# Second keys' worths moved from VectorE's one-hots into TensorE's products

## The chip, the cores and the metric

The kernel runs on one core of a Trainium2 chip. The metric is the device time of one execution in microseconds; for the kernel before, the median of three runs is 3012.89 us (3009.33 to 3015.94).

## The reference

The program is a small transformer tower over 8 sequences (b) of 512 tokens, width 64: a token embedding with neighbours, one causal attention, and a product-key memory with 8 heads. For the memory each token and head has two rows of 64 scores, one for each key set. Of each row the 16 best are taken; the 256 sums of a first and a second key are formed, and the 16 best sums select 16 rows of a table of 4096 rows for this head, weighted by a softmax:

```
scores, idx = top_k(sim, 16)                      # per key set
index = idx0[:, None] + 64 * idx1[None, :]
score = scores0[:, None] + scores1[None, :]
final_scores, pk_idx = top_k(score, 16)
final_scores = softmax(final_scores)
k = einsum(final_scores, keys_table[ind]);  v = einsum(final_scores, values_table[ind])
```

k and v feed a second causal attention with 8 heads, and its output, multiplied by Wo, is added to the tower.

## The kernel before

The eight heads are split. The last four ("gather heads") fetch their selected rows with indirect DMAs issued by GpSimd: an item is one tile of 128 tokens and one head, 16 DMAs (L487); ScalarE scales the 16 fetched rows (L901) and VectorE adds them (L1205). There are 128 items and three slots for rows, so GpSimd may run at most some two items ahead of ScalarE (its wait on `scaled`).

The first four ("dense heads") don't gather. Every one of the 4096 sums of a head is formed with bf16 products (L682, L697), exponentiated on ScalarE (L877), masked on VectorE by "is this pair among the chosen ones" (L1194), and multiplied by the whole table (L693). That is 1024 steps, 128 to a sequence. The mask needs, for each token, a "stair" of 128 numbers: 64 for the first keys and 64 for the second. A pair is chosen when the worth of its first key and that of its second key together exceed 16.5 (L1194). A second key's worth is a constant of its rank, 16 for the best down to 1 for the sixteenth; a first key's worth is counted from the chosen pairs (L1152).

The stair of a tile and head is built so, 4 per tile, 128 in all:

- VectorE compares key numbers with the 16 best of both key sets (L1162), which gives `hots`, 128 partitions x (2 x 64 keys) x 16 ranks in bf16, and multiplies it by `worth` (L1164), which holds 16 numbers for each key set.
- TensorE (L671) adds the 16 ranks up and turns the result round: 16 matmuls with a 128x128 slice of `hots` as the weights and the identity as the moving operand, all into one PSUM bank.
- ScalarE copies that bank to `stage` (L862, through the helper at L720), and from there it goes to DRAM and comes back as `tile` for the dense steps of the next sequence.

There are two `hots` buffers: the third and fourth one-hot of a tile wait until TensorE has finished with the first and second (L1158 to L1161).

Every engine runs the same order, worked out once at build time (`ORDER`, from `body_order`). For each sequence it interleaves the 128 dense steps, the 16 gather items (six beats each) of this sequence, the top-k stage of the next sequence ("top", with the `hots` steps in it), the front of the sequence after that, and the back (second attention) of the one before. Each engine plays its own part of each entry and waits on semaphores; the X banks (two), the L banks (three), and three `dprob` buffers are what couples neighbouring engines. GpSimd alone has no part in that order but its own list of indirect DMAs.

At the start VectorE waits for the weights and prepares constants: casts (L1209 to L1212, L1215) and `worth` of the second keys (L1214).

Of the kernel before, what the change touches and what calls it, by code (L numbers as in the profile page):

```python
# [5 lines left out]
BF16 = mybir.dt.bfloat16  # L6
# [3 lines left out]
ALU = mybir.AluOpType  # L10
ACT = mybir.ActivationFunctionType
AX = mybir.AxisListType

P = 128
# [3 lines left out]
DH = 4  # L18
GH = H - DH
NK = 64  # L20
TOPK = 16
# [15 lines left out]
HOTS = 2  # L37
# [179 lines left out]
def tower(nc, d, out):  # L217
    ctx = ExitStack()
    with ctx:
        def sb(name, shape, dt=F32):  # L220
            return ctx.enter_context(nc.sbuf_tensor(name, shape, dt))

        def sem(name):
            return ctx.enter_context(nc.semaphore(name))
# [4 lines left out]
        w = {n: sb(n, list(d[n].shape)) for n in CONST + K64 + ["wq_a", "wq_b", "keys"] }  # L229
# [39 lines left out]
        finx = [sb(f"finx{i}", [P, 2 * TOPK, NC], BF16) for i in range(2)]  # L269
        key_at = sb("key_at", [P, NK, TOPK], BF16)  # L270
        best16 = sb("best16", [P, 2, DH, TOPK], BF16)
        worth = sb("worth", [P, DH, 2, TOPK], BF16)
        fsum = sb("fsum", [P, 2, H])
        picked = sb("picked", [P, DH, NC])

        ident16 = sb("ident16", [P, P], BF16)
        spread = sb("spread", [P, 4, P], BF16)
        logs = sb("logs", [P, DH, 2, NK])
        rest = sb("rest", [P, DH, P])
        hots = [sb(f"hots{i}", [P, 2 * NK, TOPK], BF16) for i in range(HOTS)]  # L280
# [23 lines left out]
        at = Banks(banks, {n: sem("full_" + n) for n in names}, {n: sem("free_" + n) for n in names})  # L304
# [11 lines left out]
        fin_ready, fin_exp, hot_ready, idx_ready, wgt_ready = sem("fin_ready"), sem("fin_exp"), sem("hot_ready"), sem("idx_ready"), sem("wgt_ready")  # L316
# [174 lines left out]
        def _(pe):  # L491
            mm = nc.tensor.matmul

            def transposes(use, parts, width):
                at.wait_room(pe, *use)
                for t, a in enumerate(parts):
                    last = nc.tensor.transpose(at.bank(*use)[0:width, t * P:(t + 1) * P], a, w["ident"][:, :])  # L497
                last.then_inc(at.full(*use), 1)
# [161 lines left out]
            def top(b):  # L660
                for t in range(NT):
                    s, key = Steps(TOP), ("top", b, t)
                    yield from s.to("drop_b")
                    pe.wait_ge(logs_ready, b * NT + t + 1)
                    transposes((*key, "log"), [logs[:, hd, :, :].rearrange("p s k -> p (s k)") for hd in range(DH)], P)
                    for name, hd in STAIR_AT.items():
                        yield from s.to(name)
                        pe.wait_ge(hot_ready, (b * NT + t) * DH + hd + 1)
                        at.wait_room(pe, *key, "stair", hd)
                        for a in range(TOPK):  # L670
                            last = mm(at.bank(*key, "stair", hd)[:, 0:P], hots[hd % HOTS][:, :, a], ident16[:, :], start=(a == 0), stop=(a == TOPK - 1))  # L671
                        last.then_inc(at.full(*key, "stair", hd), 1)
                    yield from s.end()

# [35 lines left out]

            pe.wait_ge(weights_in, NW)
            play(front=front, top=top, back=back, dense=dense, gather=gather)

        @block.scalar
# [198 lines left out]
        def _(dve):  # L913
            V = nc.vector
            steps = [0]

            def mark(ins):
                steps[0] += 1
                ins.then_inc(vec, 1)
                return steps[0]  # L920
# [4 lines left out]
            def done(ins):  # L925
                wait(mark(ins))

            def over(a, n):
                return a.unsqueeze(len(a.shape)).to_broadcast(list(a.shape) + [n])
# [118 lines left out]
            def top(b):  # L1048
                for t in range(NT):
                    yield from top_tile(b, t)  # L1050

            def top_tile(b, t):
                k, key = b * NT + t, ("top", b, t)
# [56 lines left out]
                n = mark(V.tensor_scalar(bestf[:, H:LANES, :], besti[:, H:LANES, :], float(NK), None, ALU.mult))  # L1110
                yield 0
                for src, dst in ((best, cand), (bestf, candi)):
                    if src is bestf:
                        wait(n)
                    lo = 0
                    for a, na, nb in STAIR:
                        last = mark(V.tensor_tensor(
                            dst[:, :, lo:lo + na * nb].rearrange("p h (a b) -> p h a b", b=nb),
                            src[:, 0:H, a:a + na].unsqueeze(3).to_broadcast([P, H, na, nb]),
                            src[:, H:LANES, 0:nb].unsqueeze(2).to_broadcast([P, H, na, nb]), ALU.add))  # L1120
# [24 lines left out]
                n = mark(V.tensor_scalar(picked[:, :, :], cand[:, 0:DH, :], LOW, None, ALU.is_le))  # L1145
# [3 lines left out]
                lo = 0  # L1149
                for a, na, nb in STAIR:  # L1150
                    with nc.allow_low_precision(reason="counts up to 16"):
                        n = mark(V.tensor_reduce(worth[:, :, 0, a:a + na], picked[:, :, lo:lo + na * nb].rearrange("p h (a b) -> p h a b", b=nb), AX.X, ALU.add))  # L1152
                    lo += na * nb
                wait(n)
                yield 0
                for hd in range(DH):
                    hots4 = hots[hd % HOTS][:, :, :].rearrange("p (s k) a -> p s k a", s=2)
                    if hd >= HOTS:  # L1158
                        at.wait_full(dve, *key, "stair", hd - HOTS)
                    elif k:  # L1160
                        at.wait_full(dve, "top", (k - 1) // NT, (k - 1) % NT, "stair", DH - HOTS + hd)  # L1161
                    done(V.tensor_tensor(hots4, key_at[:, :, :].unsqueeze(1).to_broadcast([P, 2, NK, TOPK]),  # L1162
                                         best16[:, :, hd, :].unsqueeze(2).to_broadcast([P, 2, NK, TOPK]), ALU.is_equal))
                    V.tensor_tensor(hots4, hots4, worth[:, hd, :, :].unsqueeze(2).to_broadcast([P, 2, NK, TOPK]), ALU.mult).then_inc(hot_ready, 1)  # L1164
                    yield 0
                for h in range(DH, H, 2):
                    lane = hot[:, :, :].rearrange("p (h s) n -> p h s n", h=2)
# [7 lines left out]
                    lo = (h - DH) * TOPK  # L1175
# [34 lines left out]
            mark(V.tensor_copy(causal16[:, :], w["causal"]))  # L1210
            mark(V.tensor_copy(iota16[:, :], w["iota"][:, :]))
            mark(V.tensor_copy(key_at[:, :, :], over(w["iota"][:, :], TOPK)))  # L1212
            for hd in range(DH):
                mark(V.tensor_scalar(worth[:, hd, 1, :], w["iota"][:, 0:TOPK], -1.0, float(TOPK), ALU.mult, ALU.add))  # L1214
            n = mark(V.tensor_copy(spread[:, :, :].rearrange("p k n -> p (k n)"), w["spread"]))  # L1215
            wait(n)
            play(front=front, top=top, back=back, dense=dense, gather=gather)
# [63 lines left out]
```

## Time and profile before

| | |
|---|---|
| median of 3 runs | 3012.89 us |
| profiled execution, its time | 3008.98 us |
| its span in the trace | 3007.1 us |
| TensorE (PE) busy | 2362.3 us, 79% |
| VectorE (DVE) busy | 2566.4 us, 85% |
| ScalarE (ACT) busy | 1979.2 us, 66% |
| GpSimd (POOL) busy | 2078.5 us, 69% |
| mean granted TensorE clock | 0.919 of full speed |

Busy is the time in which an instruction ran on the engine. PE is TensorE's matmuls, PEld its weight loads, which overlap the matmuls. "idle before" an instruction is what the engine waited just before it, with what released it; "issue" means that it waited for nothing that the profile shows. The profiled execution took 3008.98 us, 3.9 us less than the median of the three runs.

### The profile page before, as it was taken

To read this page: it belongs to the slowest core of one execution; us is meant where nothing else is said; L and a number is where in the kernel's file an instruction comes from. 1 tells how busy PE (TensorE), PEld (TensorE's weight loads), DVE (VectorE), ACT (ScalarE), POOL (GpSimd) and SP (SyncE) were. 2 spreads that over 40 slices of the span, in tenths; PEclk is the share of its full clock that TensorE was granted. 3 is DMA by queue.
4 is the path that set the end of the run, shared out by engine and by line. 5 is a ranking of instruction groups with operands and counts; after the bars stand their busy time and mean duration, and the time that the engine had idled before them with its cause. 6 is when DMAs were issued, how large, how long until landed. Compare 5 with 4: busy or idle time off the path is not lost.

```text
span 3007.1 us, 44574 instructions
## 1 busy us (share of the span) xinstructions
PE 2362.3 (79%) x10848; PEld 1189.6 (40%) x10848; DVE 2566.4 (85%) x9185; ACT 1979.2 (66%) x5169; POOL 2078.5 (69%) x2084
## 2 busy tenths in 40 slices
PE   4543667787878888788877888789887888889897
PEld 2322333343433444334443444334443444444344
DVE  2798689988999999998999999998999999996542
ACT  1234546567866788568865688668775778777664
POOL 1077777777777777777777777777777777777600
PEclk7655789999999999999999999999999999999997
DMA  2022344444443444444443444444443444444521
GB/s 69 27 62 61 89 125 118 116 122 125 123 129 108 132 117 119 126 114 139 123 131 102 125 123 122 131 112 134 124 113 107 120 128 121 136 120 137 144 84 29
DMA packets 440337, 337.49 MB, mean 112 GB/s; under 512 B 184400, under 2 KB 402192, under 8 KB 440080
## 3 DMA queue, kind: packets, MB, share of 16 engines
q1 hardware_dynamic: 372176, 197.46, 22.9%
q0 software_dynamic: 66560, 136.45, 17.5%
q8 instruction: 91, 1.49, 0.2%
q14 instruction: 166, 1.36, 0.1%
q10 hardware_dynamic: 1344, 0.72, 0.1%
HBM read 299.84 MB, written 34.60 MB: 111 GB/s over the span
## 4 chain that ended last, share of the span: by engine, by line
PE 32%; DVE 31%; POOL 15%; issue 13%; ACT 8%; DMA 1%; SPq 0%; DVEq 0%; ACTq 0%; POOLq 0%
POOL rows L487 14%; PE acc L693 11%; DVE dprob L1194 6%; DVE kvo L1205 4%; PE L L682 4%; PE L L697 3%; DVE hots L1162 2%; ACT turned L901 2%; PE S L504 2%; PE X L497 2%; DVE besti L1062 2%; ACT dprob L877 2%; PE X L655 2%; DVE bestf L1174 2%; PE X L671 2%
## 5 line engine op out<-in xcount | busy, mean ns | idle before, releaser
L487 POOL DMA_INDIRECT rows<-in_table,idx x2048 | 2047.8, 1000 | 731.4 <-issue 622.3
L693 PE MATMUL acc<-dprob,block_rows 128*128 128x512 f32 x2048 | 1085.1, 615 | 9.9 <-issue 8.4
L1194 DVE SCALAR_TENSOR_TENSOR dprob<-L,dprob 128x512 f32<-128x512 f32 x1024 | 697.9, 683 | 241.4 <-ACT dprob L877 138.0
L877 ACT ACTIVATE dprob<-L 128x512 f32<-128x512 f32 x1024 | 613.6, 600 | 304.8 <-PE L L682 279.5
L901 ACT ACTIVATE turned<-rows,wgt 128x128 f32<-128x128 f32 x2048 | 705.6, 496 | 71.7 <-DMA rows<-in_table,idx 65.0
L682 PE MATMUL L<-tile,spread 128*128 128x512 bf16 x1024 | 402.6, 393 | 252.5 <-DVE dprob L1194 237.7
L693 PEld LDWEIGHTS acc<-dprob,block_rows 128*128 128x128 f32 x2048 | 398.8, 198 | 86.7 <-issue 36.2
L697 PE MATMUL L<-tile,spread 128*128 128x512 bf16 x1024 | 400.6, 391 | 25.7 <-ACT dprob L877 25.5
L1205 DVE TENSOR_REDUCE kvo<-turned 128x128 f32<-128x2048 f32 x128 | 291.5, 2277 | 18.5 <-ACT turned L901 18.3
L682 PEld LDWEIGHTS L<-tile,spread 128*128 128x128 bf16 x1024 | 103.1, 101 | 493.0 <-DVE dprob L1194 265.3
L671 PE MATMUL X<-ident,hots 128*128 128x128 bf16 x2048 | 167.5, 241 | 120.7 <-DVE hots L1164 82.7
L720 ACT ACTIVATE wide<-X 128x512 f32<-128x512 f32 (+3 forms) x352 | 163.8, 469 | 110.6 <-PE X L497 79.7
L671 PEld LDWEIGHTS X<-ident,hots 128*128 128x128 bf16 x2048 | 151.0, 151 | 185.2 <-DVE hots L1164 140.7
L697 PEld LDWEIGHTS L<-tile,spread 128*128 128x128 bf16 x1024 | 102.3, 100 | 300.0 <-issue 227.2
L1062 DVE FIND_INDEX8 besti<-best,sim 128x8 uint32<-128x64 f32 x1024 | 201.8, 219 | 0.0
L732 ACT ACTIVATE prob<-S,negmax 128x128 f32<-128x128 f32 (+3 forms) x288 | 148.2, 523 | 32.2 <-DVE negmax L1030 21.3
L1162 DVE TENSOR_TENSOR hots<-key_at,best 128x2048 bf16<-128x2048 bf16 x128 | 155.7, 1216 | 6.7 <-PE X L671 6.4
L1164 DVE TENSOR_TENSOR hots<-hots,worth 128x2048 bf16<-128x2048 bf16 x128 | 156.8, 1225 | 4.4
L655 PE MATMUL X<-wide,kvp 128*64 128x128 f32 x1280 | 101.9, 289 | 69.2 <-issue 58.9
L739 ACT ACTIVATE prob<-prob,pinv 128x128 f32<-128x128 f32 (+3 forms) x288 | 146.7, 558 | 8.6 <-DVE pinv L1007 7.3
L497 PE MATMUL X<-ident,prob 128*128 128x128 f32 x720 | 126.7, 282 | 22.2 <-ACT prob L739 19.8
L504 PE MATMUL S<-kP,qP 64*128 64x128 f32 (+3 forms) x576 | 139.2, 506 | 2.2 <-ACT prob L732 1.4
(143 smaller groups left out, 2916.5 us busy)
## 6 DMA issues: line engine op xcount, KB each, us to landing
block_rows<-in_dense SPq DMA_DIRECT2D x256, 256.0 KB
tile<-split SPq DMA_DIRECT2D x1024, 64.0 KB
rows<-in_table,idx POOLq DMA_INDIRECT x2048
kvp<-kept SPq DMA_DIRECT2D x32, 512.0 KB
split<-stage SPq DMA_DIRECT2D x32, 384.0 KB
rel<-in_rel SPq DMA_DIRECT2D x8, 1024.0 KB, 6.4
kept<-kvo SPq DMA_DIRECT2D x128, 64.0 KB
kept<-dkv SPq DMA_DIRECT2D x64, 128.0 KB
```

The lines of the kernel that those rows point to most:

```text
L487: pool.indirect_dma_start(rows[:, G % SLOTS, s, :], None, d["table"], bass.IndirectOffsetOnAxis(idx[b % 2][:, t, k:k + 1], 0)).then_inc(ro ...
L504: mm(at.bank(*key, "S", n, a)[:, 0:m], q[a * D:(a + 1) * D, i * P:m], k[a * D:(a + 1) * D, 0:m], start=True, stop=False)
L671: last = mm(at.bank(*key, "stair", hd)[:, 0:P], hots[hd % HOTS][:, :, a], ident16[:, :], start=(a == 0), stop=(a == TOPK - 1))
L682: mm(at.bank("L", n)[:, :], spread[:, n % 2, :], tile[:, u % TILES, :], start=True, stop=True).then_inc(at.full("L", n), 1)
L693: mm(acc[:, :], block_rows[:, k % RING, j, :], dprob[v % 3][:, :], start=(v % NCHUNK == 0), stop=(v % NCHUNK == NCHUNK - 1)).then_inc(bloc ...
L697: mm(at.bank("D", n)[:, :], spread[:, 2 + n % 2, :], tile[:, n // 2 % TILES, :], start=True, stop=True).then_inc(at.full("D", n), 1)
L877: fn(dprob[n % 3][:, :], at.bank("L", n)[:, :], ACT.Exp).then_inc(at.free("L", n), 1)
L901: last = fn(turned[:, G % TURNED, :, s], rows[:, G % SLOTS, s, :], ACT.Copy, scale=wgt[b % 2][:, t, h * TOPK + s:h * TOPK + s + 1])
L1062: m[r] = mark(V.max_index(inds(r)[:, lo:lo + 8], vals(r)[:, lo:lo + 8], src(r)))
L1162: done(V.tensor_tensor(hots4, key_at[:, :, :].unsqueeze(1).to_broadcast([P, 2, NK, TOPK]), best16[:, :, hd, :].unsqueeze(2).to_broadcast([ ...
L1194: V.scalar_tensor_tensor(mine[:, :], at.bank("D", v)[:, :], float(TOPK) + 0.5, mine[:, :], ALU.is_gt, ALU.mult).then_inc(at.free("D", v), 1)
L1205: V.tensor_reduce(kvo[:, G % OUTS, :], turned[:, G % TURNED, :, :], AX.X, ALU.add).then_inc(summed, 1)
```

## The change

`worth` loses its second half; the multiply at L1164 covers the first keys' 64 columns only, so 128x1024 instead of 128x2048. The second keys' one-hots stay unweighted. Their worths come from a new constant `ident_by`: sixteen identities, the one of rank a scaled by 16 - a. Each matmul of L671 is split in two, one for each half of `hots` (64 columns of weights each): the first with the identity, the second with `ident_by` of that rank, into the two halves of the bank's partitions. 16 matmuls become 32. At the start, four small instructions that wrote the second half of `worth` are replaced by sixteen that write `ident_by` from the f32 identity, 128x128 each.

```diff
-        worth = sb("worth", [P, DH, 2, TOPK], BF16)
+        worth = sb("worth", [P, DH, TOPK], BF16)
...
-        ident16 = sb("ident16", [P, P], BF16)
+        ident16, ident_by = sb("ident16", [P, P], BF16), sb("ident_by", [P, TOPK, P], BF16)
...
                         for a in range(TOPK):
-                            last = mm(at.bank(*key, "stair", hd)[:, 0:P], hots[hd % HOTS][:, :, a], ident16[:, :], start=(a == 0), stop=(a == TOPK - 1))
+                            for lo, by in ((0, ident16[:, :]), (NK, ident_by[:, a, :])):
+                                last = mm(at.bank(*key, "stair", hd)[lo:lo + NK, 0:P], hots[hd % HOTS][:, lo:lo + NK, a], by,
+                                          start=(a == 0), stop=(a == TOPK - 1))
                         last.then_inc(at.full(*key, "stair", hd), 1)
...
-                        n = mark(V.tensor_reduce(worth[:, :, 0, a:a + na], picked[:, :, lo:lo + na * nb].rearrange("p h (a b) -> p h a b", b=nb), AX.X, ALU.add))
+                        n = mark(V.tensor_reduce(worth[:, :, a:a + na], picked[:, :, lo:lo + na * nb].rearrange("p h (a b) -> p h a b", b=nb), AX.X, ALU.add))
...
-                    V.tensor_tensor(hots4, hots4, worth[:, hd, :, :].unsqueeze(2).to_broadcast([P, 2, NK, TOPK]), ALU.mult).then_inc(hot_ready, 1)
+                    V.tensor_tensor(hots4[:, 0, :, :], hots4[:, 0, :, :], worth[:, hd, :].unsqueeze(1).to_broadcast([P, NK, TOPK]), ALU.mult).then_inc(hot_ready, 1)
...
-            for hd in range(DH):
-                mark(V.tensor_scalar(worth[:, hd, 1, :], w["iota"][:, 0:TOPK], -1.0, float(TOPK), ALU.mult, ALU.add))
+            for k in range(TOPK):
+                mark(V.tensor_scalar(ident_by[:, k, :], w["ident"][:, :], float(TOPK - k), None, ALU.mult))
```

## Rows read from the trace of the kernel before

**Rows 1.** Busy time by stretch: start:end length, busy (count) of PE, PEld, DVE, ACT, POOL, clock
```profile
1400.00:1500.00 100.00, 86.87 (x484) 45.81 (x486) 93.12 (x360) 81.22 (x223) 76.40 (x78) 0.98 0.46 128
...
2700.00:2800.00 100.00, 88.56 (x385) 42.07 (x383) 62.66 (x84) 74.33 (x196) 75.76 (x80) 1.00 0.48 134
```
**Rows 2.** GpSimd's gather line: ns min/median/max, first and last start, idle before (us, times)
```profile
L487 POOL DMA_INDIRECT rows<-in_table,idx x2048: 940/944/2597, 145.2 to 2845.9; - x187
...
  issue: 622.3, 2042
...
  ACT turned L901: 1.5, 5
```
**Rows 3.** ScalarE's scaling line: whole span, then its wait from 700 to 800 us
```profile
L901 ACT ACTIVATE turned<-rows,wgt x2048: 475/492/569, 197.0 to 2874.5; 128x128 f32<-128x128 f32 x187
...
  DMA rows<-in_table,idx: 65.0, 14
...
  DMA rows<-in_table,idx: 2.9, 2
```
**Rows 4.** Busy time (count) by stretch of scalings alone (L901), then of gathers alone (L487)
```profile
100.00:700.00 600.00, 136.49 (x400) 0.77 0.35 95
100.00:2700.00 2600.00, 655.96 (x1904) 0.93 0.42 116
...
100.00:700.00 600.00, 419.30 (x416) 0.77 0.35 95
100.00:2700.00 2600.00, 1936.53 (x1931) 0.93 0.42 116
```
**Rows 5.** Busy time by stretch: two of the 32 hots phases, columns as in rows 1
```profile
1503.50:1519.60 16.10, 13.78 (x108) 8.24 (x107) 15.96 (x18) 12.56 (x34) 12.44 (x13) 1.00 0.31 82
1591.40:1606.90 15.50, 13.84 (x87) 7.39 (x86) 15.36 (x17) 8.69 (x16) 12.15 (x12) 0.90 0.29 83
```
**Rows 6.** Groups by line: busy us, mean ns of one, idle before
```profile
L1162 DVE TENSOR_TENSOR hots<-key_at,best 128x2048 bf16<-128x2048 bf16 x128 | 155.7, 1216 | 6.7 <-PE X L671 6.4
L1164 DVE TENSOR_TENSOR hots<-hots,worth 128x2048 bf16<-128x2048 bf16 x128 | 156.8, 1225 | 4.4
...
L1170 DVE TENSOR_TENSOR hot<-finx,iota 128x1728 uint16<-128x1728 bf16 x64 | 67.0, 1046 | 0.0
```
**Rows 7.** Timeline of TensorE bursts: start, us, what, count [idle before]
```profile
1511.31 1.22 PE L671 MATMUL X<-ident,hots 128*128 128x128 bf16 x16 [1.68 <-DVE hots L1164]
...
1192.47 1.09 PE L655 MATMUL X<-wide,kvp 128*64 128x128 f32 x16
...
1318.95 1.09 PE L575 MATMUL X<-wide,val 128*64 128x128 f32 x8
```
**Rows 8.** Timeline inside the hots phase that begins at 1503.5 us
```profile
1503.92 1.63 POOL L487 DMA_INDIRECT rows<-in_table,idx  x1 [0.31 <-issue]
...
1507.59 0.60 ACT L877 ACTIVATE dprob<-L 128x512 f32<-128x512 f32 x1
...
1509.25 0.38 PE L697 MATMUL L<-tile,spread 128*128 128x512 bf16 x1
...
1509.62 1.19 POOL L487 DMA_INDIRECT rows<-in_table,idx  x1 [0.30 <-issue]
...
1511.17 0.68 DVE L1194 SCALAR_TENSOR_TENSOR dprob<-L,dprob 128x512 f32<-128x512 f32 x1
...
1512.37 1.43 POOL L487 DMA_INDIRECT rows<-in_table,idx  x1 [0.30 <-issue]
```
**Rows 9.** Timeline of VectorE's constants at the start
```profile
16.82 0.23 DVE L1209 CAST ident<-ident 128x128 bf16<-128x128 f32 x1 [16.82 <-DMA prob<-in_spread]
16.96 0.22 DVE L1210 CAST causal<-kvT 128x128 bf16<-128x128 f32 x1
...
17.80 0.40 DVE L1214 TENSOR_SCALAR worth<-iota 128x16 bf16<-128x16 f32 x4
18.11 0.42 DVE L1215 CAST spread<-prob 128x512 bf16<-128x512 f32 x1
```

## The prediction

> **What bounds the kernel now.** I read the stretches of 100 us first, then the two ends of the gather (GpSimd's line and ScalarE's), then how far the one has run ahead of the other, then the stretches in which the changed instructions stand.
>
> In the middle of the kernel VectorE is busy 93%, TensorE 87%; GpSimd's 76% leaves out the gaps between its issues [rows 1]. GpSimd has a second claim to be the bound. Its gathers run from 145.2 to 2845.9 us; in all that time it waited 1.5 us for another engine, the rest is a gap of 622.3 / 2042 = 0.3 us before each [rows 2]. So it works at its own pace throughout. ScalarE, its consumer, waited 65.0 us for gathered rows in all, and by 700 to 800 us that is down to 2.9 us [rows 3]: up to there the common order keeps up with GpSimd and is held by it. After that the order falls slowly behind. At 700 us GpSimd is 416 - 400 = 16 gathers ahead of the scalings, at 2700 us 1931 - 1904 = 27 [rows 4]; 11 gathers at (2845.9 - 145.2) / 2048 = 1.3 us are 14 us. From 700 to 2700 us the order, with VectorE nearly full and TensorE close behind, is thus the slower of the two, by no more than 14 us in 2000. What the order gains beyond that meets GpSimd. After 2704 us no one-hots are left: VectorE falls to 63%, TensorE is at 89% [rows 1], and this change doesn't touch that tail.
>
> The changed work sits in 32 short "hots phases", one per tile, 24 of them after 700 us. In the two shown VectorE is busy all but 0.14 us of 15.5 and 16.1 us, TensorE 13.8 us of them [rows 5]. Nothing hides a VectorE instruction there, and little room is left beside TensorE's.
>
> **VectorE's saving.** L1162 and L1164, both 128x2048 bf16, take 1.216 and 1.225 us; L1170, the same kind at 1728 elements, takes 1.046 [rows 6]. From 2048 to 1728 that is 0.53 ns for an element, so 1024 fewer are 0.54 us: 1.225 becomes 0.68 us. Bounds: nothing saved, if the shorter form lost the rate of these rows, and half of it, 0.61 us, if the fixed part shrank too. I take 0.54. Per tile that is 4 x 0.54 = 2.2 us.
>
> **TensorE's price.** A group of 16 full matmuls takes 1.22 us at the full clock. The change makes it 32 with 64 weight columns each. L655 is the nearest row: 128*64 matmuls in f32 that go to the two halves of one bank in turn, 16 of them in 1.09 us. L575, which writes one half only, takes the same 1.09 us for 8 [rows 7]; so the halves overlap, at some 0.055 us a matmul against 0.11. At L655's step 32 take 1.09 + 16 x 0.055 = 1.97 us, 0.75 us more than now. Low end: each bf16 half costs half of a full one, 0 more. High end: each costs what L575's does, 1.09 + 24 x 0.11 = 3.7 us, 2.5 us more. I take L655's 0.75, so 3.0 us a tile.
>
> **What shows of the two after 700 us.** In a hots phase VectorE would have 15.4 - 2.2 = 13.2 us of work and TensorE 13.8 + 3.0 = 16.8 us, in a phase of 15.5 [rows 5]: the order of the two turns over inside the phase. TensorE stands idle 1.65 us in it, in part for one-hots that would now come earlier (1.68 us before the group at 1511.31) [rows 5, 7]; I let it win back half, 0.8 us, and so it ends the phase 2.2 us late. VectorE doesn't feel that at once. The mask L1194 at 1511.17 us has had its product L697 since 1509.63 (1.5 us) and an exponential since 1508.19 (3.0 us) [rows 8]; this cushion is what TensorE may be late. With the exponential's 3.0 us VectorE ends each phase 0.8 us early (2.2 - 3.0) instead of 2.2; with nothing won back and the product's 1.5 us it ends 1.5 us late (3.0 - 1.5). The other 70 us of a tile stay VectorE's. I take 0.7 us gained a tile, near the first, as the exponential comes last in the row of inputs and TensorE's first two groups fall early enough to be made up: 24 x 0.7 = 17 us. Ends: 24 x 2.2 = 53 us gained, 24 x 1.5 = 36 us lost.
>
> **GpSimd's pace.** A gather takes 0.94 us in the median, but those beside the one-hots took 1.63, 1.19 and 1.43 us [rows 2, 8]: 1.43 us more than three medians, in a phase with four pairs of L1162 and L1164, so 0.36 us a pair of 2.44 us. The pair gets shorter by 0.54 us, 22%: 0.08 us a pair, 10 us over 128 pairs. Ends: 0, and 0.54/1.225 of the whole excess, if all of it belonged to the multiply, 20 us. Only its part before 700 us counts directly, with 8 of 32 tiles 2.5 us; the rest lifts the ceiling that GpSimd sets.
>
> The Trainium skill ("SBUF — State Buffer", section "Who interferes with whom") has a rule against this term: a two-input VectorE instruction takes only the read side of the port pair that it shares with GpSimd, and the writing of descriptors needs the other side. By that rule the term is 0, and the sum 2.5 us higher. The long gathers beside the one-hots speak against it here [rows 8].
>
> **The start.** Sixteen 128x128 instructions take the place of four small ones. Two casts of that shape start 0.14 us apart, the four small ones take 0.31 us up to the next start [rows 9]: 16 x 0.14 - 0.31 = 1.9 us, between the last weight and the first mask and so on the path to the first gather. The first tile's four one-hots, ahead of that gather too, save at most 2.2 us, but TensorE's longer groups hold the two `hots` buffers, so I count 0.5 us. Together 1.4 us more; ends -0.3 and +4.
>
> **Sum** against the profiled execution: 3009.0 - 17 - 2.5 + 1.4 = 2991 us, 18 us less. It stays under the ceiling: 14 us to catch up with GpSimd and 10 us that GpSimd gains, less 1.4, are 23 us. That execution lies 3.9 us under the median of the runs shown; on the median's scale the forecast is 3012.9 - 18 = 2995 us.
>
> **Rivals.**
> (a) VectorE's saving goes through whole, because TensorE catches up between the phases, or because the halves cost nothing. For: VectorE at 99% in the phases. Then GpSimd is the ceiling, 14 + 10 to 20 - 1.4 = 23 to 33 us less: about 2985 us.
> (b) TensorE becomes the bound of the hots phases. For: 16.8 us of work in 15.5, and L671 stands ahead of the dense products L682 and L697 in TensorE's order, on which ScalarE and then VectorE wait. It decides once TensorE's delay in a phase exceeds the cushion, which with 3.0 us needs a group price over 0.95 us, and with 1.5 us is reached at 0.75. Price: up to 1.5 us in each of 24 phases, 36 us, so 3048 us at the far end and 3030 us at half. Against: the overlap of halves in the L655 row.
> (c) They cancel: the cushion eats the gain and the phases keep their length. 3012.9 - 2.5 + 1.4 = 3012 us.
>
> **How the numbers follow.** This kernel's measurement tells 0.2%, 6 us, from no change. Forecast (2985 to 3006 us) 0.42; (a) 0.16; (c) 0.22; (b) 0.20. Faster: the forecast, (a) and the fast edge of (c), 0.58. Same: 0.22. Slower: (b), 0.20. The range runs from 2974, below (a), to 3024 us, short of half of (b); about 1 in 10 is left out above and a little below.
>
> **What would show it.** L1164 at 128x1024 near 0.68 us; at 1.2 us nothing is saved. L671 with 4096 matmuls in groups of 32 at about 1.97 us; 1.2 speaks for (a), over 2.2 for (b). Hots phases near 15 us with VectorE below 95% and TensorE above it; at 17 us (b) holds. A lead of GpSimd at 2700 us of fewer than 27 gathers, and under (a) waits of ScalarE for rows after 800 us. First gather near 146.6 us. The forecast is wrong altogether if VectorE's waits for exponentials outgrow its 70 us of saved work.

## The result: 30 us slower, with VectorE's saving made in full

The changed kernel takes 3043.11 us, median of three runs (3042.22 to 3057.28), against 3012.89 us. The ratio is 1.0118, with a 95% interval of 1.0098 to 1.0138. The forecast was 2995 us and the range ended at 3024. The profiled execution took 3043.11 us, its span is 3041.3 us, 34.2 us more than before.

Groups by line of the changed kernel (busy us, mean ns of one, idle before; its VectorE lines are numbered two higher than before, L1166 is the multiply):

```profile
L672 PE MATMUL X<-ident,hots 128*64 128x128 bf16 x2048 | 271.2, 290 | 72.9 <-DVE hots L1166 47.7 <-ACT wide L722 12.4 <-DVE gate L1044 7.6
L672 PE MATMUL X<-ident_by,hots 128*64 128x128 bf16 x2048 | 271.7, 291 | 0.0
...
L1166 DVE TENSOR_TENSOR hots<-hots,worth 128x1024 bf16<-128x1024 bf16 x128 | 88.5, 692 | 4.4
```

Both prices of single instructions are close to the forecast. The multiply takes 0.692 us instead of 1.225 [rows 6]. The matmuls of the two halves are there, 2048 each. The timeline of a group shows how they run:

```profile
1518.10 0.28 PE L672 MATMUL X<-ident,hots 128*64 128x128 bf16 x1
1518.10 0.28 PE L672 MATMUL X<-ident_by,hots 128*64 128x128 bf16 x1
1518.22 0.28 PE L672 MATMUL X<-ident,hots 128*64 128x128 bf16 x1
1518.22 0.28 PE L672 MATMUL X<-ident_by,hots 128*64 128x128 bf16 x1
```

The two halves of a pair start within 0.04 us of each other, and a pair follows each 0.12 us. From the first to the end of the last of 32 this makes 2.14 us in the median group, against 1.22 for 16 whole ones [rows 7].

What the chain that ended last says of the changed kernel, by engine:

```profile
PE 40%; DVE 23%; POOL 14%; issue 12%; ACT 9%; DMA 1%; SPq 0%; DVEq 0%; ACTq 0%; POOLq 0%; another core or an unknown queue 0%
```

TensorE had 32% and VectorE 31% before. The bound has moved from a shared one towards TensorE. GpSimd's gather line of the changed kernel (ns min/median/max, first and last start; then its waits in us, times):

```profile
L487 POOL DMA_INDIRECT rows<-in_table,idx x2048: 938/944/2702, 144.5 to 2873.4; - x187
...
  issue: 617.0, 2022
...
  ACT turned L903: 33.8, 24
```

GpSimd, which waited 1.5 us for ScalarE before [rows 2], now waits 33.8 us: the common order has fallen so far behind that all three slots are full. Its first gather starts at 144.5 us, against 145.2 before [rows 2], and the ninth tile's first one-hots, past 700 us, still start 3 us earlier than before. So nothing of the loss lies at the start.

**Where in a tile the time is lost.** One tile's hots phase and what follows, VectorE alone. Before:

```profile
1762.38 1.21 DVE L1162 TENSOR_TENSOR hots<-key_at,best 128x2048 bf16<-128x2048 bf16 x1
...
1777.06 0.68 DVE L1194 SCALAR_TENSOR_TENSOR dprob<-L,dprob 128x512 f32<-128x512 f32 x1
1777.66 1.05 DVE L1170 TENSOR_TENSOR hot<-finx,iota 128x1728 uint16<-128x1728 bf16 x1
1778.63 0.68 DVE L1194 SCALAR_TENSOR_TENSOR dprob<-L,dprob 128x512 f32<-128x512 f32 x1
1779.23 0.95 DVE L1030 TENSOR_REDUCE negmax<-S 128x2 f32<-128x768 f32 x1
...
1784.23 0.17 DVE L1034 RECIPROCAL pinv<-psum 128x2 f32<-128x2 f32 x1 [0.27 <-ACT prob L732]
```

The same tile in the changed kernel:

```profile
1776.28 1.22 DVE L1164 TENSOR_TENSOR hots<-key_at,best 128x2048 bf16<-128x2048 bf16 x1
...
1787.85 1.23 DVE L1164 TENSOR_TENSOR hots<-key_at,best 128x2048 bf16<-128x2048 bf16 x1 [0.79 <-PE X L672]
...
1792.87 0.69 DVE L1196 SCALAR_TENSOR_TENSOR dprob<-L,dprob 128x512 f32<-128x512 f32 x1 [1.50 <-PE L L699]
1794.00 0.96 DVE L1032 TENSOR_REDUCE negmax<-S 128x2 f32<-128x768 f32 x1 [0.45 <-PE S L506]
...
1798.45 0.69 DVE L1196 SCALAR_TENSOR_TENSOR dprob<-L,dprob 128x512 f32<-128x512 f32 x1 [0.31 <-PE L L699]
1801.43 0.17 DVE L1036 RECIPROCAL pinv<-psum 128x2 f32<-128x2 f32 x1 [2.29 <-ACT prob L734]
```

Before, VectorE waits once in these 22 us, 0.27 us for ScalarE's exponentials of the other attention (L732). In the changed kernel it waits 0.79 + 1.50 + 0.45 + 0.31 + 2.29 = 5.3 us. It has saved 2.1 and ends 17.20 - 13.9 = 3.3 us later against the kernel before (1801.43 against 1784.23 at the end, 1776.28 against 1762.38 at the start).

Counted from the tile's first one-hot, one can follow where this comes from. The mask at 1778.63 us had been ready for 2.0 us before: its product, the input that came last, ended at 1776.66. In the changed kernel the same mask starts at 1792.87, 1.5 us of waiting included, and is 0.3 us late. So TensorE's delay at this point was about 2.0 + 0.3 = 2.3 us, and the cushion of this mask took up nearly all of it. The remaining 3.0 us are lost at the waits behind it: 0.5 at the scores, 0.4 at the next mask and 2.0 at the exponentials, for which VectorE had to wait before the change already. ScalarE stood behind TensorE there, too: before, it waited 1.74 us for the product of L612, until 1778.81, and was idle for only 0.19 us from there to these exponentials.

The 0.27 us are not in every tile: they stand in 6 of the 24 tiles after 700 us, and in 13 of the 24 VectorE has no wait over 0.1 us between the first one-hot and 9 us after the last. The chain that ended last says more than this wait. The same tile before, its pieces as start, us, what:

```profile
1772.87 1.24 DVE hots L1164
...
1774.15 1.22 PE X L671 x16
...
1778.78 1.14 PE X L671 x16
```

From 1766.97 to 1774.10 us the chain runs through VectorE, and from 1774.15 on through TensorE's work for more than 8 us, two of the four groups in it. Summed over the 9th to the 31st tile, 2.1 us of the 4.9 us that a tile's groups take lie on the chain before, and 4.0 us of the 9.8 us of one-hots; in the changed kernel 7.7 of 8.6 us of groups and 0.9 of 7.6 us of one-hots. So before the change the two engines took turns in setting the pace of a phase, and TensorE had next to no room to take anything over.

The stretches themselves, first up to that reciprocal, then up to the next hots phase (columns as in rows 1). Before:

```profile
1762.40:1784.20 21.80, 18.61 (x124) 10.60 (x124) 21.32 (x24) 16.72 (x46) 17.09 (x16) 1.00 0.45 120
1784.20:1846.00 61.80, 53.92 (x285) 28.19 (x286) 57.02 (x261) 51.47 (x144) 46.87 (x50) 1.00 0.46 127
```

Changed kernel:

```profile
1776.30:1801.40 25.10, 22.07 (x184) 14.42 (x187) 19.55 (x24) 17.16 (x46) 19.78 (x18) 1.00 0.40 113
1801.40:1863.00 61.60, 53.26 (x280) 28.07 (x286) 56.87 (x261) 51.25 (x143) 46.66 (x50) 1.00 0.46 126
```

The first stretch is longer by 3.3 us, and TensorE's busy time in it by 3.5 us. The second is 0.2 us shorter: next to nothing is made up in it. This tile is one of the dearer ones. From the first one-hots of the 13th tile to those of the 29th the kernel before takes 1074.3 to 2443.0 us, 85.5 us a tile, the changed one 1080.2 to 2472.6 us, 87.0 us a tile; single tiles grow by -0.7 to 3.3 us. So 1.5 us are lost a tile; 24 of them make 36 us, about the 34 us by which the span is longer.

### The profile page after: what moved, and what is told of

Read it like the earlier page. It is cut to its first block, busy times and chain, and to the rows that moved or that the text cites. A ratio compares the mean times of both kernels' runs of the same rounds, so it can differ in the third digit from the quotient of the medians.

```text
span 3041.3 us, 48480 instructions
## 1 busy us (share of the span) xinstructions
PE 2428.0 (80%) x12694; PEld 1288.8 (42%) x12896; DVE 2506.3 (82%) x9197; ACT 1981.3 (65%) x5169; POOL 2079.3 (68%) x2084
## 3 DMA queue, kind: packets, MB, share of 16 engines
q8 instruction: 107, 1.75, 0.2%
## 4 chain that ended last, share of the span: by engine, by line
PE 40%; DVE 23%; POOL 14%; issue 12%; ACT 9%; DMA 1%; SPq 0%; DVEq 0%; ACTq 0%; POOLq 0%; another core or an unknown queue 0%
POOL rows L487 14%; PE acc L695 13%; PE X L672 6%; DVE dprob L1196 5%; ACT turned L903 3%; PE L L684 3%; PE L L699 3%; DVE kvo L1207 3%; PE X L497 3%; PE S L504 3%; DVE besti L1064 2%; PE X L655 2%; ACT dprob L879 2%; ACT prob L734 2%; PE X L600 1%
## 5 line engine op out<-in xcount | busy, mean ns | idle before, releaser
L487 POOL DMA_INDIRECT rows<-in_table,idx x2048 | 2048.7, 1000 | 756.7 <-issue 617.0
L684 PE MATMUL L<-tile,spread 128*128 128x512 bf16 x859 | 336.5, 392 | 214.0 <-DVE dprob L1196 206.4
L695 PEld LDWEIGHTS acc<-dprob,block_rows 128*128 128x128 f32 x2048 | 396.1, 196 | 83.6 <-issue 34.2
L699 PE MATMUL L<-tile,spread 128*128 128x512 bf16 x987 | 383.3, 388 | 35.4 <-ACT dprob L879 26.6
L672 PE MATMUL X<-ident,hots 128*64 128x128 bf16 x2048 | 271.2, 290 | 72.9 <-DVE hots L1166 47.7
L672 PEld LDWEIGHTS X<-ident,hots 128*64 128x64 bf16 x2048 | 255.9, 216 | 134.0 <-DVE hots L1166 71.0
L672 PE MATMUL X<-ident_by,hots 128*64 128x128 bf16 x2048 | 271.7, 291 | 0.0
L672 PEld LDWEIGHTS X<-ident_by,hots 128*64 128x64 bf16 x2048 | 256.0, 216 | 0.0
L1164 DVE TENSOR_TENSOR hots<-key_at,best 128x2048 bf16<-128x2048 bf16 x128 | 155.7, 1217 | 16.1 <-PE X L672 15.3
L722 ACT ACTIVATE stage<-X 128x128 bf16<-128x128 f32 x128 | 35.6, 278 | 182.6 <-PE X L672 171.1
```

Of the source, the lines that this page charges most:

```text
L487: pool.indirect_dma_start(rows[:, G % SLOTS, s, :], None, d["table"], bass.IndirectOffsetOnAxis(idx[b % 2][:, t, k:k + 1], 0)).then_inc(ro ...
L672: last = mm(at.bank(*key, "stair", hd)[lo:lo + NK, 0:P], hots[hd % HOTS][:, lo:lo + NK, a], by, start=(a == 0), stop=(a == TOPK - 1))
L684: mm(at.bank("L", n)[:, :], spread[:, n % 2, :], tile[:, u % TILES, :], start=True, stop=True).then_inc(at.full("L", n), 1)
L695: mm(acc[:, :], block_rows[:, k % RING, j, :], dprob[v % 3][:, :], start=(v % NCHUNK == 0), stop=(v % NCHUNK == NCHUNK - 1)).then_inc(bloc ...
L699: mm(at.bank("D", n)[:, :], spread[:, 2 + n % 2, :], tile[:, n // 2 % TILES, :], start=True, stop=True).then_inc(at.full("D", n), 1)
L722: fn(dst, src, ACT.Copy, scale=scale).then_inc(at.free(*use), 1)
```

## The experiments

Each kernel was run with the kernel before on the same chip; differences are against its median there (3011.97 to 3013.43 us). Theory T: TensorE's longer groups delay everything that follows in the common order. The rivals were the one-hot buffers, the scaled identities with their start, and a saving of VectorE that is worth nothing.

**The VectorE part alone** (the kernel before, second keys' worths left out)

```diff
-V.tensor_tensor(hots4, hots4, worth[:, hd, :, :].unsqueeze(2).to_broadcast([P, 2, NK, TOPK]), ALU.mult)
+V.tensor_tensor(hots4[:, 0, :, :], hots4[:, 0, :, :], worth[:, hd, 0, :].unsqueeze(1).to_broadcast([P, NK, TOPK]), ALU.mult)
... # both with .then_inc(hot_ready, 1)
```

> The kernel before with the VectorE part of the change alone: the multiply covers the first keys' half (128x1024), TensorE's 16 whole matmuls stay, so the second keys' worths are left out of the computation. Theory T (TensorE's longer groups stand ahead of the dense products in its order and eat more than the saving): with the price gone the saving of 0.53 us x 128 shows in part, 3013 falls by 5 to 30 us, to 2983 to 3008. Rival N (VectorE's saving was never worth anything, its instructions wait for TensorE at the end of each hots phase anyway): 3009 to 3016. Rival B (two buffers for the one-hots are the limit): also faster, as TensorE's groups are short again.

Measured: 2968.24 us, 44 us less, ratio 0.986 (0.9838 to 0.9883). The saving is worth more than I gave it; the rival of a worthless saving is out. The chain by engine and the gather group of this kernel:

```profile
POOL 61%; issue 20%; PE 10%; DVE 6%; ACT 1%; DMA 1%; SPq 0%; POOLq 0%; DVEq 0%; ACTq 0%
...
L487 POOL DMA_INDIRECT rows<-in_table,idx x2048 | 2020.7, 987 | 729.8 <-issue 623.6
```

With the saving passed on, GpSimd is the bound, with 61% of the chain and 20% "issue", which is where the gaps between its gathers are booked. Its last gather starts at 2818.3 instead of 2845.9 us, and ScalarE's last scaling at 2835.9 instead of 2874.5: 28 us of the gain are GpSimd's, 11 us are lag made up (28.6 less 17.6 us), together 39 of the 40 us by which the profiled span is shorter.

**The TensorE part alone** (the full multiply kept, 32 half matmuls with the plain identity)

```diff
-last = mm(at.bank(*key, "stair", hd)[:, 0:P], hots[hd % HOTS][:, :, a], ident16[:, :], ...)
+for lo, by in ((0, ident16[:, :]), (NK, ident16[:, :])):
+    last = mm(at.bank(*key, "stair", hd)[lo:lo + NK, 0:P], hots[hd % HOTS][:, lo:lo + NK, a], by, ...)
```

> The kernel before with the TensorE part alone: 32 half matmuls with the plain identity, the full multiply kept on VectorE. Theory T: each group takes 2.04 instead of 1.22 us, 3.3 us a tile, and the later end of a hots phase is passed on to every engine: 35 to 79 us more than before (24 tiles x 1.5 to 3.3), 3048 to 3092 us, so slower than the full change. Rival B (one-hot buffers): VectorE makes a one-hot each 2.44 us or slower, a group of 2.04 us keeps up, so at most 10 us more, 3013 to 3023. Rival H (the halves are harmless, the loss of the full change comes from the start or from VectorE's shorter form): 3013.

Measured: 3063.54 us, 51 us more, ratio 1.0177 (1.0155 to 1.0199). It lies in T's range. The scaled identities and their start are out as the cause, since this kernel has none, and its chain is 39% TensorE and 25% VectorE, near the full change's. The two parts don't add: -44 and +51 would make +7, the full change has +30. Where TensorE is the bound the saving is worth 3063.54 - 3043.11 = 20 us (18 against the repeated runs below), not 44.

**Whole matmuls by scaled identities**

```diff
-for lo, by in ((0, ident16[:, :]), (NK, ident_by[:, a, :])):
-    last = mm(at.bank(*key, "stair", hd)[lo:lo + NK, 0:P], hots[hd % HOTS][:, lo:lo + NK, a], by, ...)
+last = mm(at.bank(*key, "stair", hd)[:, 0:P], hots[hd % HOTS][:, :, a], ident_by[:, a, :], ...)
...
-V.tensor_scalar(picked[:, :, :], cand[:, 0:DH, :], LOW, None, ALU.is_le)
+V.scalar_tensor_tensor(picked[:, :, :], cand[:, 0:DH, :], LOW, share[:, :].unsqueeze(1).to_broadcast([P, DH, NC]), ALU.is_le, ALU.mult)
```

`share` holds 1/(16 - a) for each pair's first rank a. The matmul then multiplies the first keys' half by 16 - a, which gives the count back, and the second keys' half, which needs just that.

> The change without the split: 16 whole matmuls, each with the scaled identity of its rank, 16 - a; the first keys' counts are divided by 16 - a beforehand (the instruction that marks the chosen pairs multiplies by a constant 1/(16 - a) in the same pass), so everything is computed. VectorE's multiply stays at 128x1024. Theory T: a group takes 1.22 us again and the time is that of the VectorE part alone within 4 us. Rival H (scaled identities, sixteen constants at the start, or the short multiply are what costs): it stays at 3035 to 3045 us.

Measured: 2974.94 us, 37 us less, ratio 0.9883 (0.9863 to 0.9903). This is the full change without its split (with the counts of the first keys divided beforehand), and it beats both kernels, so the scaled identities are not what costs. From the 9th to the 31st tile no group of L671's work is on its chain. It missed the "within 4 us" of the run above by 2.7 us. Its chain and gather group:

```profile
POOL 68%; issue 22%; PE 6%; DVE 2%; DMA 1%; ACT 1%; SPq 0%; POOLq 0%; DVEq 0%; ACTq 0%
...
L488 POOL DMA_INDIRECT rows<-in_table,idx x2048 | 2023.2, 988 | 730.1 <-issue 624.2
```

**The same with its constants made later**, while VectorE waits for the first front's products:

```diff
+if b == 0:                      # at stage "h_" of VectorE's front
+    for k in range(TOPK):
+        mark(V.tensor_scalar(ident_by[:, k, :], w["ident"][:, :], float(TOPK - k), None, ALU.mult))
...
-# the same loop, ahead of the first mask
...
```

The rows of `share` are made at the later place, too.

> The version with whole matmuls by scaled identities, with its constants (sixteen scaled identities, the row of 1/(16 - a)) made while VectorE waits for the first front's products instead of ahead of the first mask. The e1 run without them was 4.7 us shorter in its span. If they are the reason: 2968 to 2972 us. If the difference lies in the instruction that marks the chosen pairs or is chance: 2973 to 2977.

Measured: 2972.82 us, 39 us less, ratio 0.9876 (0.986 to 0.9893). First gather at 143.3 instead of 145.8 us. The start is worth some 2 us, which the run-to-run spread hardly lets one tell; it is the fastest complete version here by its median, and not separated from the one above.

**Three buffers for the one-hots**

```diff
-HOTS = 2
+HOTS = 3
-hots4 = hots[hd % HOTS][:, :, :]...
+hots4 = hots[(k * DH + hd) % HOTS][:, :, :]...     # waits for the stair three earlier
...
```

TensorE counts the buffers in the same way, and `picked` is held in bf16 to make room.

> The full change with three buffers for the one-hots instead of two (picked is held in bf16 to make room). Theory T: VectorE's wait for a free buffer was 15 us in all and mostly stands for a wait that comes a little later anyway: 3037 to 3045 us. Rival B (the buffers are what couples the two engines): at least half of the loss comes back, 3028 us or less.

Measured: 3053.67 us (3043.43 to 3061.63), ratio 1.0131 (1.0103 to 1.0159). VectorE's one-hots no longer wait for TensorE; nothing came back. Instead VectorE's masks wait longer for the products, and GpSimd for ScalarE. Waits of the kernel with three buffers (us, times, longest):

```profile
DVE dprob L1195 <- PE L L699: 151.2, 161, 5.1
...
POOL rows L487 <- ACT turned L903: 67.0, 31, 6.8
```

In the full change with two buffers these two were 134.5 and 33.8 us in the run of 3043 us. Whether the third buffer itself costs 10 us needed the next run.

**The full change again**, five rounds:

> The full change again, in more rounds beside the others, to see whether three buffers (3054 us, 3043 to 3062) were really slower than it. If the change alone spreads over 3042 to 3058 as its first three runs did, the third buffer neither helps nor harms. If it stays within 3 us of 3043, the third buffer costs some 10 us.

Measured: 3046.01 us, ratio 1.0104 (1.0088 to 1.0121), single runs from 3044.21 to 3060.02. With the first three runs one and the same kernel lies between 3042.2 and 3060.0 us, at a mean granted clock of 0.925 to 0.929 in the five runs under 3047 us and 0.923 to 0.926 in the three above 3051. The runs with three buffers, 3043.43 to 3061.63, lie on the same span, so the third buffer neither helps nor harms as far as this can tell. The waits above are those of a long run: in the one of 3060 us with two buffers the two are 145.2 and 53.2 us. So the rival of the buffers is out: half of the loss would have had to come back.

**The halves one after the other** instead of in turn

```diff
-for a in range(TOPK):
-    for lo, by in ((0, ident16[:, :]), (NK, ident_by[:, a, :])):
+for lo in (0, NK):
+    for a in range(TOPK):
...         # the matmuls themselves as before, 64 columns each
```

> The full change with the 32 half matmuls in another order: first all 16 of the first keys' half, then all 16 of the second keys' half, instead of in turn. Theory T (the two halves run side by side when they alternate, a pair every 0.12 us, 2.14 us a group): without the partner each half matmul still takes the spacing of a weight load. If the alternation is worth what the two f32 rows said, a group takes 16 x 0.12 x 2 = 3.8 us, 1.7 us more x 4 x 24 to 32 tiles: 160 to 215 us more than the change, 3205 to 3260. Rival L (the loads alone set the pace, 0.06 us for each load of 64 columns, side by side or not): the group stays at 2.1 us and the time within 5 us of 3043.

Measured: 3189.6 us, 178 us more than before and 147 more than the change, ratio 1.0595 (1.0577 to 1.0613). One group of this kernel on TensorE, from 1864.77 to 1868.40 us:

```profile
1864.77 1.77 PE L674 MATMUL X<-ident,hots 128*64 128x128 bf16 x13
1866.27 0.33 PE L674 MATMUL X<-ident_by,hots 128*64 128x128 bf16 x1
1866.38 0.28 PE L674 MATMUL X<-ident,hots 128*64 128x128 bf16 x1
...
1866.68 1.72 PE L674 MATMUL X<-ident_by,hots 128*64 128x128 bf16 x13
```

Thirteen matmuls of one half follow each other at (1.77 - 0.28) / 12 = 0.12 us, then three of each half alternate, then thirteen of the other half come at 0.12 again: 3.63 us. A half by itself thus costs the 0.12 us that a pair in turn costs, and a whole 128x128 matmul (1.22 - 0.23) / 15 = 0.066 us, with the 0.23 us of a single one in the trace of before. Two halves in sequence are thus the high end of the forecast for a group, 3.7 us, and not what the change ran. So two halves do overlap, as forecast from the f32 rows; but what they overlap to is not the price of one whole matmul. That the weight loads by themselves set the pace, whatever the order, is out: the order alone costs 1.5 us a group.

**How much of TensorE's price shows, and where it may lie.** Four kernels on the version with whole matmuls, in which only some of a tile's four groups are split in halves:

```diff
-last = mm(at.bank(*key, "stair", hd)[:, 0:P], hots[hd % HOTS][:, :, a], ident_by[:, a, :], ...)
+for lo, hi in (((0, NK), (NK, P)) if hd == 3 else ((0, P),)):      # then hd >= 2, hd < 2, hd == 0
+    last = mm(at.bank(*key, "stair", hd)[lo:hi, 0:P], hots[hd % HOTS][:, lo:hi, a], ident_by[:, a, :], ...)
```

> The version with whole matmuls by scaled identities (2975 us), with only the fourth head's group split in halves, so one group in four at 2.14 us. Theory C (GpSimd's own pace hides the first part of the price): 0.93 us a tile, 22 to 30 us, of which the slack up to GpSimd's pace hides about half: 2975 to 2992. Rival P (every microsecond of TensorE in a hots phase is passed on from the first): a quarter of the 68 us between 2975 and 3043, 2992 or more.

> The same with the third and fourth heads' groups split. Theory C: the hidden part is used up, the rest is passed on whole: 2995 to 3015. Rival P, in proportion: 3009. Both ends of the phase the same: the step from one to two split groups is larger than that from none to one under C and equal to it (17 us) under P.

> As the run with the third and fourth heads' groups split (3007 us), but the first and second heads' are split instead. The prediction held that TensorE makes up what it loses early in a hots phase. If so, the two early groups cost less than the two late ones: 2978 to 2992 us. If TensorE has no room anywhere in the phase, the place makes no difference: 3003 to 3011 us.

> Only the first head's group split; the counterpart with the fourth head's split took 2983 us. If the early price is made up: 2973 to 2978 us. If the place makes no difference: 2981 to 2985 us.

Measured, medians, with ratios to the kernel before:

| groups split | us | ratio (95%) |
|---|---|---|
| none (as above) | 2974.94 | 0.9883 (0.9863 to 0.9903) |
| the first | 2986.21 | 0.9908 (0.9892 to 0.9925) |
| the fourth | 2983.02 | 0.9904 (0.9888 to 0.9921) |
| the first two | 3004.84 | 0.9974 (0.9964 to 0.9985) |
| the last two | 3006.74 | 0.9986 (0.9976 to 0.9996) |
| all four (the change) | 3043.11, 3046.01 | 1.0118, 1.0104 |

One group split costs 8 to 11 us, the second 19 to 24 more, the third and fourth together 36 to 41, so 18 to 21 each. In full a group would cost 0.92 us (2.14 - 1.22) in 32 tiles, 29 us. The first is in part hidden: the version with none split goes at GpSimd's pace (68% of its chain), so the common order has some time to give; this reading fits the chains, and no run isolates it. With the fourth group split the chain already reads otherwise:

```profile
PE 36%; DVE 28%; POOL 15%; issue 12%; ACT 8%; DMA 1%; SPq 0%; DVEq 0%; ACTq 0%; POOLq 0%
```

From there each group passes on 18 to 24 of its 29 us, about two thirds to four fifths. And where in the phase it stands makes no difference that these runs can tell: first against fourth 3.2 us, first two against last two 1.9 us, with the opposite sign. My forecast had the early groups "made up"; they are not, or no more than the late ones.

**No multiply at all** (the first edit above taken to its end: neither half is weighed, the worths are left out altogether, and `hot_ready` is raised by the compare). It asks whether GpSimd's gathers get shorter in proportion to VectorE's two-input work.

```diff
-V.tensor_tensor(hots4[:, 0, :, :], hots4[:, 0, :, :], worth[:, hd, 0, :].unsqueeze(1).to_broadcast([P, NK, TOPK]), ALU.mult)
```

> The kernel before without the multiply on the one-hots at all, so no key is weighed: the stairs are wrong, all else is done. With the multiply halved the mean gather fell from 1.000 to 0.987 us. If the VectorE instruction on two inputs holds GpSimd's gathers up in proportion to its time, the other half gives again 0.012 to 0.016 us a gather, mean 0.971 to 0.976, and as GpSimd sets the pace there, 25 to 32 us less than with the half multiply: 2936 to 2944 us. If the multiply has nothing to do with it (the Trainium skill, SBUF — State Buffer, section Who interferes with whom, says that such an instruction takes only the read side of the shared port pair), the mean stays at 0.987 and the time at 2962 to 2970.

Measured: 2988.89 us, 24.5 us less than before, ratio 0.9912 (0.9895 to 0.9929), and 21 us more than with half the multiply (2968.24). Both expectations missed. Chain by engine and gather group of this kernel:

```profile
POOL 69%; issue 21%; PE 6%; DVE 2%; DMA 1%; ACT 1%; SPq 0%; POOLq 0%; DVEq 0%; ACTq 0%
...
L487 POOL DMA_INDIRECT rows<-in_table,idx x2048 | 2044.6, 998 | 727.9 <-issue 624.1
```

GpSimd is the bound, and its mean gather is longer, 0.998 us against 0.987, though VectorE has 0.69 us less to do a group: 2044.6 - 2020.7 = 24 us, which covers the difference of 21 us. The mean gather over the kernels is 1.000 us before, 1.000 in the change, 0.987 with half the multiply, 0.988 with whole matmuls, 0.992 with one group split, 1.005 with TensorE's part alone. It follows no single amount of VectorE work. Which instructions of the order a gather happens to fall beside would explain it, but that is argued; no run here isolates it, and it stays open.

## Why the prediction was wrong

The mechanism that decided is the rival (b), given 0.20: TensorE becomes the bound of the hots phases. It was priced to 1.5 us a phase, 3048 us, and the range stopped at 3024, short of half of that effect. The runs show it: TensorE's part alone costs 51 us, the change without its split is 37 us faster than the kernel before, and the loss grows with the number of split groups. By the steps of the prediction:

1. **VectorE's saving**: right. 0.68 us forecast, 0.692 measured.
2. **TensorE's price**: a little small. 1.97 us forecast, 2.14 measured: a pair takes 0.12 us where the f32 row gave 0.11 [rows 7]. The added 0.92 us (0.75 forecast) stands just below the 0.95 that I gave as (b)'s threshold with the full cushion. The Trainium skill ("TensorE: Matmul & The Clock Gate", section "Weight-path perf modes — Fast Weight Load (FWL) and DoubleRow") has a rule that would have spoken for a dearer half: weights are loaded at the fast rate only when there are 128 weight columns and the type isn't f32. This case's traces fit it: 0.066 us for a whole bf16 matmul and 0.12 for one with 64 columns, half the columns for nearly twice the time. The weight loads' own records fit, too: 0.217 us in the median for 64 columns in the changed kernel, 0.149 for 128 before. That the lost fast load is the cause was not isolated.
3. **What shows of the two after 700 us**: this step failed. I read a cushion of 1.5 to 3.0 us from one mask in the middle of a phase [rows 8], took it for the room of the whole phase, let TensorE win back 0.8 us, and left the rest of the tile to VectorE. First, the 1.5 us are misread (below); the 3.0 us are right for that mask. Second, that cushion doesn't hold for what comes after. In the tile above a mask at the phase's end had 2.0 us, which took up TensorE's delay nearly whole; the exponentials behind it had none, and 2.0 of the 3.3 us of loss appear there. The chain ran through TensorE in parts of the phases, and of the rest of a tile, already before the change. Third, nothing that shows is won back: early and late groups cost the same within 3 us, and the stretch behind the phase makes up 0.2 us of 3.3. Forecast were 0.7 us gained a tile, measured 1.5 us lost; this is 2.2 us x 24 = 53 us, the error of the forecast (48 us) and a little more. The error in the price itself, 4 x 0.17 = 0.7 us a tile, is a third of it at most.
4. **GpSimd's pace**: forecast 10 us faster over the kernel. The mean gather of the change is 1.000 us as before, so nothing of this term shows here, as the rule of the Trainium skill ("SBUF — State Buffer", section "Who interferes with whom") had it, by which a two-input VectorE instruction does not hold up the writing of descriptors. Of the kernels that go at GpSimd's pace two had 0.987 and 0.988 (24 us less over 2048 gathers), but the one without any multiply 0.998, so the runs settle neither the rule nor my proportion. The order fell further behind instead of catching up: at 2700 us GpSimd is 1912 - 1876 = 36 gathers ahead, where it was 27 [rows 4].
5. **The start**: the constants took 2.17 us up to the next start, forecast 16 x 0.14 = 2.24; the first gather came 0.7 us earlier than before in one profile of the change and at the same time in the other, instead of 1.4 us later. So the term was too large; what gave the time back is not shown. Made later, the constants gave a median 2 us lower, within the spread.
6. **Rival (a) and the ceiling**: the ceiling exists, and it is GpSimd. Its size was off: 23 to 33 us forecast, 44 and 37 measured, of which 28 us were GpSimd's (10 to 20 forecast) and 11 the lag made up (14 forecast).

The cushion of 1.5 us mixes two dense steps. L697 and L1194 each ran 1024 times, and counted through, the product of the mask at 1511.17 us is this one, which ended at 1505.62:

```profile
1505.24 0.38 PE L697 MATMUL L<-tile,spread 128*128 128x512 bf16 x1
```

The product of 1509.63 us is that of the next mask, at 1515.03. So the mask had its product for 5.5 us and its exponential, the last of its inputs, for 3.0. The far end of (b) was 3.0 - 1.5 = 1.5 us a tile with this cushion. That 1.5 us were also measured, and that its 3048 us come near 3043, is in part luck.

The saving and the price do not add, either. Alone they gave -44 and +51, together +30. When TensorE is the bound, 18 to 20 us are left of VectorE's saving. Parts of the one-hots still lie on the chain there (1.1 us a tile with TensorE's part alone), which may be why, but no run isolates it.

## What to carry to other kernels

Follow the chain that ended last through the stretch that changes, for both engines between which the work moves, and ask of each input behind the stretch how long it had been there. One instruction's cushion in the middle, 3.0 us here, says nothing about the next: 2.0 us at one mask and none at the exponentials 6 us later. In this kernel, with one order over several engines, TensorE busy 85 to 89% of a phase beside VectorE at 98 to 99% had next to no room, so work moved to it had to cost it nearly nothing. Here that was to be had by keeping the product whole and folding the inverse factor into a smaller operand: 2974.9 us (2972.8 with later constants), 1.2% less than before, where the split cost 1.2%.

## What the hardware showed

- bf16 matmuls with 128 moving columns: with 128 weight columns one in 0.066 us, with 64 one in 0.12 us, two that go to the two halves of a bank in turn also 0.12 us. Splitting a whole product in halves is 1.75 times as dear in turn (2.14 / 1.22 us) and 3 times as dear in sequence (3.63 / 1.22).
- With the halves in sequence, the records show matmuls of the second half that start among the last three of the first half, ahead of their place in the order, in at least 115 of 128 groups. In the group shown: 1866.27 us against 1866.38, 1866.50 and 1866.62.
- Taking away the second half of VectorE's multiply, too, lengthened GpSimd's mean gather from 0.987 to 0.998 us and the kernel by 21 us.
- One kernel on one core lay between 3042.2 and 3060.0 us, with mean granted clocks of 0.929 and 0.923 of full speed at the two ends.
